# A small expert block moved from behind the routed turns to ahead of them, and edge counts loaded ahead of the last scatter

**Profile.** The page is one execution under the profiler, slowest core; times in us unless marked ns, Lnnn a source line. Parts: engine busy times, 40 slices in busy tenths (PEclk is TensorE's granted clock), DMA queues, the critical chain, the costliest instruction groups (busy, mean ns, idle before and its releaser), DMA issues. The chain is left out here.

```text
span 1773.0 us, 20965 instructions
## 1 busy us (share of the span) xinstructions
PE 1719.4 (97%) x8008; PEld 1071.3 (60%) x8008; DVE 745.7 (42%) x1548; ACT 396.3 (22%) x740; POOL 646.0 (36%) x535
## 2 busy tenths in 40 slices
PE   9999999998999999999999999999999999999996
PEld 6466445544444677755477775556777667766642
DVE  5886011422732432155455554853332322222238
ACT  1000000001411000110177772832100222222132
POOL 0666883031000046767788862000210322222203
PEclk9999999998999999999899999999999999999998
DMA  9654116074170034333322222814353999999941
GB/s 345 203 164 126 2 3 165 1 212 119 68 300 5 0 99 120 100 96 100 88 53 59 53 45 64 209 48 157 88 169 127 378 400 416 411 410 400 370 122 58
DMA packets 103673, 281.44 MB, mean 159 GB/s; under 512 B 61728, under 2 KB 69138, under 8 KB 91201
## 3 DMA queue, kind: packets, MB, share of 16 engines
q1 hardware_dynamic: 28755, 218.54, 33.6%
q0 software_dynamic: 67792, 50.53, 13.0%
q10 hardware_dynamic: 7050, 11.34, 2.0%
HBM read 250.10 MB, written 29.80 MB: 158 GB/s over the span
## 5 line engine op out<-in xcount | busy, mean ns | idle before, releaser
L608 POOL DMA_INDIRECT table_d<-wring x85 | 173.4, 2040 | 105.6 <-issue 67.4
L380 PE MATMUL bank<-wring,region_a 128*125 128x512 f32 x480 | 207.6, 593 | 1.6 <-DVE region_a L754 0.7
L993 POOL DMA_INDIRECT wring<-xl_d,wring x85 | 109.5, 1289 | 257.3 <-DMA xr_d<-flat_b 231.4
L380 PEld LDWEIGHTS bank<-wring,region_a 128*125 128x125 f32 x480 | 89.7, 188 | 115.2 <-issue 114.2
L2393 PEld LDWEIGHTS bank<-picked_t,wring 128*128 128x128 f32 x1152 | 131.0, 194 | 10.8 <-issue 10.8
L1006 POOL DMA_INDIRECT score_d<-wring x85 | 110.2, 1297 | 73.7 <-DMA score_d<-wring 45.7
L2393 PE MATMUL bank<-picked_t,wring 128*128 128x128 f32 x1152 | 132.9, 278 | 3.7 <-issue 3.7
L396 PE MATMUL bank<-flat_d,wring 128*128 128x312 f32 (+1 forms) x512 | 135.0, 426 | 0.0
L396 PEld LDWEIGHTS bank<-flat_d,wring 128*128 128x128 f32 x512 | 97.0, 189 | 37.7
L993 POOL DMA_INDIRECT wring<-xr_d,wring x85 | 107.9, 1270 | 25.9 <-issue 24.1
L2400 PE MATMUL bank<-wring,small_t 128*64 128x256 f32 x640 | 73.3, 382 | 2.7 <-issue 2.7
(11 more groups left out here) (441 smaller groups left out, 2675.8 us busy)
## 6 DMA issues: line engine op xcount, KB each, us to landing
wring<-in_experts SPq DMA_DIRECT2D x57, 2048.0 KB, 13.3
wring<-in_L_Ws SPq DMA_DIRECT2D x6, 2048.0 KB, 11.2
table_d<-eq_buf SPq DMA_DIRECT2D x2, 3072.0 KB, 28.3
score_d<-no_edge SPq DMA_DIRECT2D x2, 3072.0 KB, 32.0
wring<-table_d POOLq DMA_DIRECT2D x10, 610.4 KB, 7.4
wring<-score_d SPq DMA_DIRECT2D x5, 1093.8 KB
wring<-pid_d ACTq DMA_DIRECT2D x17, 312.5 KB, 4.0
wring<-in_edge_w ACTq DMA_DIRECT2D x17, 312.5 KB, 4.5
```

Source lines behind the costliest of these rows:

```text
L380: ins = pe.matmul(bank[0:R, :], act_t[:, k, tok(t)], w[:, k * HALF:(k + 1) * HALF], start=(k == 0), stop=(k == chunks - 1))
L608: pool.indirect_dma_start(out=tables_d[b % 2], out_offset=bass.IndirectOffsetOnAxis(ap=edge_at[:, b:b + 1], axis=0), in_=edge_sums[:, b, : ...
L993: pool.indirect_dma_start(out=to[:, g % 2, j, :], out_offset=None, in_=table, in_offset=bass.IndirectOffsetOnAxis(ap=index[:, b:b + 1], ax ...
```

**Starting point.**

- time, median of 3 runs: 1774.23 us (1774.0 to 1775.93)
- the profiled execution's own time: 1774.9 us
- its span: 1773.0 us
- PE busy: 1719.4 us (97% of the span)
- DVE busy: 745.7 us (42%)
- ACT busy: 396.3 us (22%)
- POOL busy: 646.0 us (36%)
- moved by DMA: 281.44 MB, mean 159 GB/s
- DMA share in 1400 to 1640 us: 1.00 to 1.01, at 400 to 413 GB/s

**Reference program.**

```python
def _time(s):            # space part -> time part
    return sqrt(clip(sum(s * s, -1, keepdims=True) + 1, 1e-6))
def _llinear(x, W, b):
    s = x @ W.T + b
    return concatenate([_time(s), s], -1)
def _lmlp(x, W1, b1, W3, b3, W2, b2):
    s = silu(_llinear(x, W1, b1)[..., 1:]) * _llinear(x, W3, b3)[..., 1:]
    return _llinear(concatenate([_time(s), s], -1), W2, b2)
def _lresnet(x, y, w):
    z = x + w * y
    inner = -z[..., :1] ** 2 + sum(z[..., 1:] ** 2, -1, keepdims=True)
    return z / sqrt(clip(-inner, 1e-6))
scores = softmax(xt @ gate_w.T)             # 16 experts, two for each token
top_w, top_i = top_k(scores, 2)
for e in range(16):                         # the reference scans all experts
    z = _lresnet(y, _lmlp(xt, *expert[e]), w_te[:, e:e + 1])
    y = where(hit_te[:, e:e + 1], z, y)
out = _lresnet(y, _lmlp(xt, Ws1, bs1, Ws3, bs3, Ws2, bs2), 1.0)
```

**Modification.** The extra small block is number 0 now and runs first: its two products stand ahead of the first big block's gate product, its down product behind it. A turn then works on small block i + 1. Its weights go to slots 4, 5 and 2, so the loads of the first turn into these slots come later. Behind the loop only the shared product is left; the rows loaded back and the shared rows change places in the ring, and VectorE and ScalarE take them in another order. In the attention, the counts of the first two tiles and an output bias are asked for ahead of the wait for the scattered scores.

```diff
 
                     load_split(counts[t % 2].rearrange("r n k -> r (n k)"), pairs_d[tok(t), :], count_in[t % 2])
 
+                sp.wait_ge(logits_made, GROUPS_E + 1)
+                for t in range(2):
+                    load_counts(t)
+                sp.wait_ge(hsem["q_used"], UNITS)
+                sp.dma_start(bo, a["L1_bo"].to_broadcast([R, D]).rearrange("r (a c) -> r a c", a=2)).then_inc(bias_in, 16)
                 sp.wait_ge(scores_out, 16 * EB)
                 for t in range(2):
                     load_scores(t)
-                    load_counts(t)
-                sp.wait_ge(hsem["q_used"], UNITS)
-                sp.dma_start(bo, a["L1_bo"].to_broadcast([R, D]).rearrange("r (a c) -> r a c", a=2)).then_inc(bias_in, 16)
                 for t in range(2, T):
                     sp.wait_ge(exps_made, 2 * (t - 1))
                     load_scores(t)
...
-                small_expert = sp.value_load(expert_i[0:1, 1, 0:1], min_val=0, max_val=NE1 - 1)
+                first_small = sp.value_load(expert_i[0:1, 1, 0:1], min_val=0, max_val=NE1 - 1)
+                small_expert = sp.value_load(expert_i[0:1, 1, 1:2], min_val=0, max_val=NE1 - 1)
+                load_expert(sp, first_small, 0, 4)
+                load_expert(sp, first_small, 1, 5)
                 sp.wait_ge(*wt.freed[-4])
                 load_expert(sp, expert, 0, 0)
-                load_expert(sp, small_expert, 1, 4)
-                load_expert(sp, small_expert, 2, 5)
                 sp.wait_ge(*wt.freed[-3])
                 load_expert(sp, expert, 1, 1)
                 sp.wait_ge(*wt.freed[-2])
-                load_expert(sp, expert, 2, 2)
+                load_expert(sp, first_small, 2, 2)
                 sp.wait_ge(*wt.freed[-1])
                 load_expert(sp, small_expert, 0, 3)
         s12.close()
...
-        SHARED_AT = 2 * 4096
-        PICKS_AT = SHARED_AT + T * D
-        picks = slots[:, PICKS_AT:PICKS_AT + 2 * T * D].rearrange("r (t n d) -> r n t d", n=2, t=T)
+        PICKS_AT = 2 * 4096
+        SHARED_AT = PICKS_AT + 2 * T * D
+        picks = slots[:, PICKS_AT:SHARED_AT].rearrange("r (t n d) -> r n t d", n=2, t=T)
         shared_out = slots[:, SHARED_AT:SHARED_AT + T * D].rearrange("r (t d) -> r t d", d=D)
...
-            def load_biases(s, j):
-                expert = s.value_load(expert_i[0:1, 0, bass.ds(j, 1)], min_val=0, max_val=NE1 - 1)
-                small_expert = s.value_load(expert_i[0:1, 1, bass.ds(j, 1)], min_val=0, max_val=NE1 - 1)
+            def load_columns(s, expert):
                 s.dma_start(b13[:], bias_rows[bass.ds(expert, 1), :, :]
                             .rearrange("e p c -> (e p) c")).then_inc(biases_in, 16)
+
+            def load_small_row(s, j):
+                small_expert = s.value_load(expert_i[0:1, 1, bass.ds(j, 1)], min_val=0, max_val=NE1 - 1)
+                s.dma_start(bias_row[:, D:], a["expert_bias_rows"][bass.ds(small_expert, 1), :]).then_inc(rows_in_all, 16)
+
+            def load_rows(s, j, expert):
                 s.dma_start(bias_row[:, 0:D], a["expert_bias_rows"][bass.ds(expert, 1), 2 * INTER:]).then_inc(rows_in_all, 16)
-                s.dma_start(bias_row[:, D:], a["expert_bias_rows"][bass.ds(small_expert, 1), :]).then_inc(rows_in_all, 16)
+                load_small_row(s, j + 1)
+
+            def big_expert(s, j):
+                return s.value_load(expert_i[0:1, 0, bass.ds(j, 1)], min_val=0, max_val=NE1 - 1)
...
+                def first_block():
+                    pe.wait_ge(small_picked, 1)
+                    small_product(weights(4, -1), 0)
+                    small_product(weights(5, -1), 1).then_inc(gu_filled, 1)
+                    big_gate(0)
+                    pe.wait_ge(small_made, 1)
+                    turn_units()
+                    pe.wait_ge(small_squared, 1)
+                    sum_units()
+                    pe.wait_ge(small_in, 32)
+                    turn_small(pe, bank_ts)
+                    for (at, n), bank in zip(TOKEN_PIECES, (bank_o0, bank_o1)):
+                        pe.matmul(bank[0:1, 0:n], ones[:, 0:1], sq_sum[:, at:at + n], start=True, stop=True)\
+                            .then_inc(s_filled, 1)
+                    small_down(weights(2, -1), 0)
+
+                def routed(i, first):
+                    if not first:
+                        big_gate(i)
+                    pe.wait_ge(small_picked, i + 2)
                     for n, ins in big_product(weights(1, i), up_part):
                         if n % 2:
                             ins.then_inc(u_filled, 1)
                     pe.wait_ge(picked_in, 16 * i + 32)
-                    if not first:
-                        pe.wait_ge(os_made, i)
+                    pe.wait_ge(os_made, i + 1)
                     turn_big(pe)
...
-                    pe.wait_ge(small_made, i + 1)
+                    pe.wait_ge(small_made, i + 2)
                     turn_units()
-                    pe.wait_ge(small_squared, i + 1)
                     big_down(w, 0)
-                    w = weights(5, i)
-                    pe.wait_ge(small_turned, i + 1)
-                    small_down(w, before_time=lambda: pe.wait_ge(small_timed, i + 1)).then_inc(os_filled, 1)
-
+                    small_down(weights(5, i), i + 1)
+
+                first_block()
                 turns = turn_loop(pe, routed)
+                pe.wait_ge(time_made, 2)
+                halves = [None, None]
+                for n in range(2 * T):
                     t, h = n // 2, n % 2
-                    for k in ks:
+                    if n < 2:
+                        halves[h] = weights(h, turns)
+                    if n == 1:
+                        pe.wait_ge(small_picked, turns + 2)
+                    if n == 5:
+                        pe.wait_ge(os_made, turns + 1)
+                    if n == 6:
+                        pe.wait_ge(o_made, turns * 2)
+                    if n >= 8:
+                        pe.wait_ge(d_emptied, SHARED_FROM + n - 7)
+                    for k in range(K):
                         ins = pe.matmul(tail_banks[n % 8][0:R, :], hid_t[:, k, tok(t)],
...
-                small_product(weights(3, turns), 0)
-                small_product(weights(4, turns), 1).then_inc(gu_filled, 1)
-                pe.wait_ge(time_made, 2)
-                halves = [weights(0, turns)]
-                shared_half(0, range(4))
-                pe.wait_ge(small_made, turns + 1)
-                turn_units()
-                pe.wait_ge(small_squared, turns + 1)
-                sum_units()
...
-                small_down(weights(5, turns)).then_inc(os_filled, 1)
...
-                        pe.wait_ge(small_picked, turns + 1)
-                    if n == 2:
-                        pe.wait_ge(o_made, turns * 2)
-                    if n == 7:
-                        pe.wait_ge(os_made, turns + 1)
-                    if n >= 8:
-                        pe.wait_ge(d_emptied, SHARED_FROM + n - 7)
-                    shared_half(n, range(K)).then_inc(d_filled, 1)
+                    ins.then_inc(d_filled, 1)
...
+                small_hidden(0)
+                small_time(0)
+                v.wait_ge(ts_filled, 2)
+                keep_small(v, bank_ts)
+                for n, ((at, cols), bank) in enumerate(zip(TOKEN_PIECES, (bank_o0, bank_o1))):
+                    v.wait_ge(s_filled, TIME_FROM + n + 1)
+                    v.tensor_scalar(hid_t[0:1, 0, at:at + cols], bank[0:1, 0:cols], 1.0, 1e-6, ALU.add, ALU.max)\
+                        .then_inc(time_clipped, 1)
+                small_rows_out(0)
...
-                    small_hidden(i)
-                    v.wait_ge(ts_filled, i + 2)
+                    small_hidden(i + 1)
+                    v.wait_ge(ts_filled, i + 3)
                     keep_small(v, bank_ts)
-                    small_time(i)
+                    small_time(i + 1)
...
-                    if not first:
-                        v.wait_ge(small_stored, 16 * i)
-                    small_rows_out(i)
+                    v.wait_ge(small_stored, 16 * i + 16)
+                    small_rows_out(i + 1)
...
-                small_hidden(turns)
-                small_time(turns)
+                dot_picks(0)
                 take_shared(0)
-                v.wait_ge(small_stored, turns * 16)
-                small_rows_out(turns)
+                dot_picks(1)
                 take_shared(1)
-                dot_picks(0)
+                dot_picks(2)
+                dot_picks(3)
                 take_shared(2)
-                dot_picks(1)
-                dot_picks(2)
-                take_shared(3)
-                dot_picks(3)
                 dot_picks(4)
...
-                take_shared(4)
+                take_shared(3)
                 mix_picks(0)
                 mix_picks(1)
+                take_shared(4)
                 take_shared(5)
...
+                load_small_row(s, 0)
+                expert = big_expert(s, 0)
```

(183 more changed lines are left out.)

4 lines of the change are left out of this document (removed).

**Effect.** Run time stayed within half a per cent, down by 0.3%.

| | before | after |
|---|---|---|
| time, median (runs on the same chips) | 1773.32 us (8 runs) | 1768.24 us (8 runs) |
| ratio, after to before | | 0.997, 95% interval 0.9955 to 0.9984 |
| the profiled execution's own time | 1774.9 us | 1764.34 us |
| its span | 1773.0 us | 1762.0 us |
| routed stage's first PE instruction to the end | 417.65 us | 410.26 us |

The change makes the kernel about 5 us faster, 0.3%. The two profiled executions lie 11 us apart, which is more: the one after is the fastest of its eight. So the stages are compared from a mark inside each span, and the first mark is the first TensorE instruction of the routed stage, 1355.35 before and 1351.74 after.

The account below looks back on a forecast made before the run. VectorE's late chain was taken to set the end; moving the small block would gain 7.8 us, to about 1766 us, but a stall of about 8 us returns it: 1773.5 us predicted, range 1765 to 1779.

Parts of the forecast that it names:

- VectorE's late chain as the bound: At the kernel's end, VectorE's chain, begun late with the routed-row loads at 1697.72, sets the end, not TensorE.
- The sum behind it: After the turns: if the 11.4 us block hides in front, row loads come at 1689.1, last add gains 7.8 us.
- The stall in front: Ahead of the turns, TensorE waits about 8 us for the small bias GpSimd spreads, which returns the gain.
- The counts priced at nothing: In the attention, early edge counts change the time by nothing, as the scores still land when they did.
- The prediction's own rival: At GpSimd's first broadcast: rows simply not fetched earlier for want of need, so 1766 us; faster by over 0.2%: 0.42.

**Why the prediction was right in its range and wrong in its step.**

**What decided the measured outcome.** The kernel became 5 us faster (1773.32 to 1768.24 us, ratio 0.997, 0.9955 to 0.9984). That is a gain of about 8 us from the moved small block, which lets VectorE's last chain start earlier, less what the early loads of counts and output bias cost: with the block moved and these loads left in their place the kernel took 0.9954 of the time of before (1765.48 us), with only these loads moved 1.0029 (1778.85 us).

**VectorE's late chain as the bound: right.** The prediction read the end as set by VectorE's combination, which starts with the loads of the routed rows, not by TensorE's stream. In the changed kernel the loads come 9.7 us earlier against the stream's end, and the last shared half is added 0.6 us behind that end instead of 9.0. When these loads alone were held back, 13.3 us later against the start of the shared product, the kernel took 1779.41 us, and from that start to the end it was 91.5 us instead of 78.6; 1.7 us of the difference are TensorE's stream itself, which ran slower in that trace (70.62 us, not 68.93). With the loads early the bound has passed almost to TensorE, as the prediction's sum assumed: VectorE waits 2.69 us for its sixth half.

**The sum behind it: right.** The forecast for a block that hides in front was that the loop ends 328.5 us behind the stage's first instruction, the row loads follow at 333.8 and the end comes at about 410. The trace of the changed kernel has 328.9, 334.1 and 410.3 us. The 7.8 us forecast for this branch became about 8 us in the run with the block alone.

**The stall in front: wrong, and it was the likeliest case.** The small block needs its bias spread over the partitions by GpSimd before TensorE can go on with it. The prediction took the 17.76 us of idle ahead of GpSimd's first broadcast as one delay that stays, had the small bias ready at 1377 us of the old span and TensorE waiting 8 us, and so let the gain vanish: 1773.5 us. There was no such wait; the block's gated units were ready 1 us ahead of TensorE. TensorE's first 64 matmuls were slow in that trace (9.90 us, at a mean granted clock of 0.71); where they took 7.13 us, in the run that asked for both bias rows ahead of the first broadcast, TensorE waited 0.5 us. The 17.76 us were two things in a row: 8.8 us until the bias rows had landed, and 9.0 us from a record on GpSimd's queue, MODIFY_POOL_CONFIG, to the first broadcast. In the changed kernel that record comes straight behind the gather of the small block's rows, and the start-up runs beside the bias row's landing, so the broadcast starts 10.3 us behind the stage's first instruction instead of 19.45. Asking for both rows first left it at 10.3; a separate instruction between the wait for the row and the broadcast, which puts the record behind that wait, moved it to 11.7; only the two together brought it to 14.1, with 1.4 us of waiting on TensorE. The prediction's own rival, that the broadcast had simply not been needed earlier, gave 1766 us and was close, though the mechanism was the overlap.

On this start-up the Trainium skill, "GPSIMD Engine Reference", section 2.1 Instruction dispatch, says that the first call of a freshly loaded GpSimd routine pays about 6 us from MODIFY_POOL_CONFIG on, less the wait for its event, with no instruction visible for it. The traces agree on the place and the invisibility. They show 5.7 us in the two runs where the record came behind a separate wait in the changed kernel, and 9.0 us in the kernel before and in the changed kernel. The row's landing does not seem to set these 9.0 us: in the two runs with the separate wait the record came 5.4 and 5.8 us after the row was asked for, so by an estimate from these it had landed about 4 us ahead of the broadcast in the changed kernel and about 2 us ahead of it with both rows asked for first, and both have 9.0 us from the record on.

**The counts priced at nothing: wrong by 3 to 5 us.** The prediction had the scores land when they did. Their load takes no longer than before (8.0 us from issue to first use, 7.6 after), but the prediction did not look at what runs when the counts are fetched: GpSimd's chain of scatters of the edge scores, each of which waits for the one before it to land. With four count loads and the load of the output bias issued into it, one scatter waits 6.5 us, or two wait 4.2 to 5.1 us, where most wait some 2, and the last ten take 31.8 to 35.5 us in the six traces with the early loads, against 27.2 and 29.3 without. The scatters end later, and the scores are asked for only then. Which of the early loads does it, counts or bias, was not tried.

The range held the time because it reached down to the rival's 1766 us. That the likeliest time, 1773.5 us, lay no farther off than 5 us was luck: two errors of opposite sign, a stall of 8 us that did not come and a cost of 3 to 5 us that was not counted, partly cancelled.

**What to carry to other kernels.**

An idle time whose end the profile can't assign may be several waits in a row: look on the engine's queue for records that the timeline leaves out before treating it as one fixed cost, and ask which of them can run beside each other in the new place. When an engine falls behind the one that feeds it, move up whatever starts its chain; the gain is at most the lag it had, here 9.0 us, since the feeding engine's stream sets the end then. A load is not free because its data lie ready: issued into a chain of transfers that wait for one another, it can cost more than it saves, as here, and is worth trying behind the chain.

**What the runs showed of the hardware that was not expected.**

- The first broadcast on GpSimd came 5.7 us behind the record MODIFY_POOL_CONFIG in two runs, and 9.0 to 9.4 us behind it in the other six traces. What makes the difference was not tried. The load on the DMA engines does not sort them: their mean busy share from the record to the broadcast was 0.33 and 0.55 in the two, and 0.39 to 0.72 in the six.
- With five loads issued by SyncE among GpSimd's scatters, one scatter waited 6.5 us for the landing of the one before in two traces, and two waited 4.2 to 5.1 us in four, where most waited 1.6 to 2.0 us.
- The same 64 small matmuls at the head of the stage took 9.90 us in one execution and 7.13 us in another, each after 2.79 us of idle on TensorE. The first is from the changed kernel, the second from the run that asked for both bias rows first. The rows by stage give a mean granted clock of 0.71 in the first case, so part of it at the lower of the two levels (1.2 and 2.4 GHz), and of 1.00 in the second, as these two lines show (stretch, its length, busy time of PE, PEld, DVE, ACT and POOL, granted clock, DMA share, GB/s):

```profile
1351.74:1361.57 9.83, 9.83 (x64) 6.44 (x64) 0.00 (x0) 0.00 (x0) 0.91 (x1) 0.71 0.49 182
```

```profile
1359.85:1366.90 7.05, 7.05 (x64) 5.38 (x64) 0.00 (x0) 0.00 (x0) 0.91 (x1) 1.00 0.65 248
```
